# New orders of the pieces on every engine of a vision-tower kernel, and GpSimd's decoding products placed one by one

## The chip, the cores and the metric

One Trainium2 chip, eight cores. The program runs on all of them, each with two of the sixteen images, and no core talks to another. The metric is the device time of the slowest core in microseconds; beside it stands the span that the profiler saw on that core, from its first to its last instruction.

## What is computed

The reference, cut to what matters (shapes for the whole batch; a core has B = 2 images of 192 tokens and 512 channels):

```python
# token mixer: an S4D kernel evaluated at 512 positions
K = 2 * einsum("chn,hnl->chl", C * (exp(dtA) - 1) / A, exp(dtA * ell)).real   # h, 192 x 512
# gated delta rule, 16 heads of 16 (keys) and 32 (values)
qk, vg = xn @ qk_w.T, xn @ vg_w.T
q, k, v = silu(causal_conv4(...))                      # q and k then normalised
beta, g = 2 * sigmoid(...), -exp(A_log) * softplus(...)
S = S * exp(g_t); S = S + k_t (v_t - k_t S) * b_t; o_t = q_t S      # token by token
h = h + (rmsnorm(o) * silu(gate)) @ o_w.T
# feed-forward with FP4 weights, group scales in fp16
h = h + rmsnorm((silu(x2 @ Wg.T) * (x2 @ Wu.T)) @ Wd.T)             # 1408 hidden columns
```

`xn` and `x2` are `h` after a layer norm.

## The kernel before

The 192 tokens of both images are worked on in three chunks `c` of 64 tokens (128 rows). A chunk goes through: `angles`, `params` and `build` (VectorE; `build(c, part)` in eight parts) make a table of complex exponentials in `tab`; `tokens` (TensorE) multiplies it out, `evac` (ScalarE) and `rows_` (VectorE) bring the result into `htok`; `stats` (VectorE), `root` (GpSimd) and `centred` (ScalarE) make the layer norm, `normalise` and `columns` turn it round; `project`, `logits` and `opened` are its projections on TensorE; `taken` and `conv` the convolution, `gates`, `rates_`, `widen`, `spread`, `decays`, `masked`, `norms`, `betas`, `expand` the decays and normed keys; `products` and `relate` give the 16x16 matrices of each block, `invert` inverts them (it ends in `k_inv`, line 895), `turned` and `factors` put them in place; then four steps `s` of `recur` with `solve` and `carry` on VectorE; `squares`, `output` and `attend` end the delta rule (lines 947 to 964). The feed-forward follows: `stats`, `root(c, 1)`, `lifted`, `second`, six pairs `hidden(c, j)` of hidden columns (TensorE line 1318, ScalarE 1276, VectorE 974), `down_first` and `down` (1460, 1468, 1282, 979 to 981).

The first-use setup of the exponentials is made in two ranges `k`, the first chunk and the other two: `widths`, `inverse`, `turns`, `grown`, `weighted` on VectorE, `weights` on GpSimd, `sines` and `powers` on ScalarE.

The packed FP4 weights come as nine pieces `q`: 0 to 3 the first layer, 4 to 8 the second. SyncE loads codes and scales into two buffers in turn (lines 554 to 574); `load(q)` waits until piece q - 2 is decoded by both engines. VectorE's `unpack(q)` (779 to 781) turns the nibbles into FP8 codes, and the product of a tile with its scales is made by GpSimd for the first `POOL_TILES[q]` tiles (`codes`, line 1034) and by VectorE for the rest (`scale`, line 788). `hidden(0, j)` needs the first `NEEDED[j]` pieces, `down_first(0)` six, `down(0)` all nine.

The order of the work is written out by hand, one list for each engine: `sp_order`, `dve_order`, `pool_order`, `act_order`, `pe_order`. Each engine goes through its list in order, and semaphores with constant values hold it back until its inputs are there. Waits that protect a PSUM bank are computed from the lists (`emptied_4`, `emptied_5`, `emptied_6`). ScalarE loads a table whenever a piece needs another set than the one loaded (line 1066).

```python
NEEDED = [1, 2, 3, 3, 4, 4]
POOL_TILES = [4, 4, 1, 1, 1, 1, 0, 0, 0]
def codes(q):                                    # GpSimd
    pool.wait_ge(unpacked, q + 1)
    for tile, value in coded(q)[:POOL_TILES[q]]:
        pool.tensor_tensor(tile, value, scales[:, q % 2, 0:tile.shape[-1]], ALU.mult).then_inc(pool_decoded, 1)
```

## Time and profile before

| what | us |
|---|---|
| median of 3 runs (lowest, highest) | 402.95 (402.52, 405.06) |
| the profiled execution's own time | 403.62 |
| its span on core 5, the slowest | 401.8 |
| spans of the eight cores | 396.9 to 401.8 |
| busy: VectorE / TensorE / ScalarE / GpSimd | 238.6 / 218.5 / 107.0 / 39.4 |

The mean granted clock of TensorE was 0.812 to 0.831 of full speed on the cores. PE in the rows is TensorE, DVE VectorE, ACT ScalarE, POOL GpSimd, SP SyncE; "idle before" names the time that an engine stood before an instruction, and what released it.

### The profile page before, as it was taken

Reading aid. Unit: us, or ns where it says so; the run is one execution under the profiler, and the core shown is the slowest. Engines: PE = TensorE matmul, PEld = TensorE weight load, DVE = VectorE, ACT = ScalarE, POOL = GpSimd, SP = SyncE. Lnnn points to the kernel's source line nnn. Section 1 sums busy time; section 2 is a strip of 40 time slices with the busy share of each in tenths; the row PEclk is TensorE's granted clock in tenths of the full one; section 3 lists DMA queues with packets and bytes.
Section 4 is the critical chain, followed back from the end, with each engine's and each line's share of the span. In section 5 each row is a group of like instructions: output and inputs, shape, how many; then the busy total and the mean of one; then the engine's idle time right before and its main releaser. Section 6 shows DMA issues by size and latency. Waiting matters only on the chain. (4 is left out here: it accounts for less than half of the span.)

```text
span 401.8 us, 8740 instructions; the slowest of 8 cores (396.9 to 401.8 us)
## 1 busy us (share of the span) xinstructions
PE 218.5 (54%) x3684; PEld 177.8 (44%) x3684; DVE 238.6 (59%) x616; ACT 107.0 (27%) x230; POOL 39.4 (10%) x65
## 2 busy tenths in 40 slices
PE   0001108860055629577777395538569077959992
PEld 0000007740044329457766232538549075428960
DVE  5899999985945957247864575974632912230100
...
PEclk9999999895555677968998589858959769997997
...
DMA packets 6968, 10.91 MB, mean 27 GB/s; under 512 B 2192, under 2 KB 3472, under 8 KB 6928
## 3 DMA queue, kind: packets, MB, share of 16 engines
...
HBM read 9.55 MB, written 0.79 MB: 26 GB/s over the span
## 5 line engine op out<-in xcount | busy, mean ns | idle before, releaser
L1318 PE MATMUL ps<-x2T,wgu 128*128 128x128 f32 x528 | 74.3, 309 | 9.0 <-DVE wgu L788 3.4
L1318 PEld LDWEIGHTS ps<-x2T,wgu 128*128 128x128 f32 x528 | 72.0, 223 | 10.7 <-DVE wgu L788 3.6
L974 DVE TENSOR_TENSOR hid<-sg,ps 128x256 f32<-128x256 f32 (+1 forms) x18 | 7.2, 398 | 70.0 <-ACT sg L1276 70.0
L1330 PE MATMUL ps<-tab 128*32 128x32 f32 x384 | 5.8, 228 | 52.0 <-DVE tab L744 52.0
L1330 PEld LDWEIGHTS ps<-tab 128*32 128x32 f32 x384 | 5.1, 140 | 53.3 <-issue 37.3
L1318 PE MATMUL ps<-xT,wqkv 128*128 128x128 f32 x192 | 25.9, 304 | 0.0
L1318 PEld LDWEIGHTS ps<-xT,wqkv 128*128 128x128 f32 x192 | 25.5, 219 | 0.0
L1313 PE MATMUL ps<-consts,xn 128*128 128x128 f32 x24 | 5.8, 385 | 33.0 <-ACT xn L1133 22.7
L1066 ACT ACT_TABLE_LOAD x18 | 23.1, 1283 | 1.0 <-PEq L1479 0.7
L1276 ACT ACTIVATE sg<-ps 128x256 f32<-128x256 f32 (+1 forms) x18 | 6.5, 363 | 61.8 <-PE ps L1318 61.8
L808 DVE SCALAR_TENSOR_TENSOR cv<-cb,consts,cv 128x128 f32<-128x128 f32 x72 | 20.6, 349 | 3.5 <-ACT cv L1163 2.9
L1406 PE MATMUL ps<-arena 32*32 32x32 f32 x256 | 5.2, 222 | 28.9 <-DVE arena L930 24.6
L1460 PE MATMUL ps<-wdn,hid 128*128 128x512 f32 x36 | 18.1, 657 | 2.8 <-DVE wdn L788 2.8
L1313 PEld LDWEIGHTS ps<-consts,xn 128*128 128x128 f32 x24 | 3.7, 191 | 35.5 <-ACT xn L1133 23.4
L1034 POOL TENSOR_TENSOR wgu<-code,scales 128x704 f32<-128x704 fp8e4 x10 | 15.2, 1548 | 37.4 <-DVE code L781 37.4
L1126 ACT ACTIVATE ex<-ps,consts 128x256 f32<-128x256 f32 x12 | 6.9, 678 | 39.4 <-PE ps L1330 39.4
L1406 PEld LDWEIGHTS ps<-arena 32*32 32x32 f32 x256 | 4.0, 132 | 30.0 <-DVE arena L930 25.6
L1318 PE MATMUL ps<-wo,arena 128*128 128x512 f32 x24 | 13.6, 719 | 4.3 <-DVE arena L960 4.3
L1245 ACT ACTIVATE arena<-ps 128x128 f32<-128x128 f32 x12 | 3.3, 277 | 43.5 <-PE ps L1406 43.5
L1468 PE MATMUL ps<-wdn,hid 128*128 128x512 f32 x30 | 13.5, 599 | 0.8 <-issue 0.8
L1044 POOL TENSOR_SCALAR stat<-stat 128x1 f32<-128x1 f32 x6 | 1.3, 222 | 124.1 <-DVE stat L799 124.0
L1318 PE MATMUL ps<-xT,wg 128*128 128x128 f32 x96 | 13.4, 307 | 0.0
...
## 6 DMA issues: line engine op xcount, KB each, us to landing
...
scales<-in_gus SPq DMA_DIRECT2D x32, 22.0 KB, 5.0
...
```

Source lines behind the costliest of these rows:

```text
L808: i = dve.scalar_tensor_tensor(rows(cv[:, m, :]), cb[:, m, :, q:q + TC], taps[:, m, q:q + 1], rows(cv[:, m, :]), ALU.mult, ALU.add)
L974: dve.tensor_tensor(hid[:, m:m + w, :].rearrange("p m r -> p (m r)"), sg[:, n % 2, 0:w * P], ps[:, 4 + n % 2, 2 * P:(2 + w) * P], ALU.mult ...
L1034: pool.tensor_tensor(tile, value, scales[:, q % 2, 0:tile.shape[-1]], ALU.mult).then_inc(pool_decoded, 1)
L1066: act.preload_act_table_set(name)
L1126: i = act.activation(ex[:, :, h, q8].rearrange("p l q -> p q l"), ps[:, 0, :].rearrange("p (q l) -> p q l", l=NB)[:, q8, :], ACT.Copy, sca ...
L1276: act.activation(sg[:, n % 2, 0:w * P], ps[:, 4 + n % 2, 0:w * P], ACT.Silu, scale=FP8_SCALE).then_inc(f_sg, 1)
L1313: i = pe.transpose(dst[:, k * P:(k + 1) * P], src[:, k * P:(k + 1) * P], ident)
L1318: i = pe.matmul(dst, left(k), right(k), start=(k == 0), stop=(k == n - 1))
L1330: i = pe.matmul(ps[32 * s:32 * s + 32, 0, col:col + NB], e[:, 2:4].rearrange("p r e -> p (r e)"), e[:, 0:2].rearrange("p r e -> p (r e)"), ...
L1406: i = pe.matmul(ps[part, 7, P + DV * u:P + DV * u + DV], tri[c][part, NS * u + s, :], resid[part, u, :], start=True, stop=True)
L1460: pe.matmul(ps[:, 6, :], hid[:, k, :], wdn[:, k, :], start=(k == 0), stop=False)
L1468: i = pe.matmul(ps[:, 6, :], hid[:, k, :], wdn[:, k, :], start=False, stop=(k == KF - 1))
```

## The change

The five lists keep the same pieces, except that VectorE's `codes(6)` to `codes(8)` are written as `unpack` and `scale`, that `scale` is cut otherwise, and that GpSimd's `codes` takes a range of tiles, so that each product has a place of its own. SyncE's list is as before. New waits: `params(c)` waits for `g_kb` of the chunk before, `invert` ends with a wait for its own `k_inv`, and `opened` waits for `xT` and for the weights. In `invert` the test for the last product is by a flag instead of by the tile. The diff, with unrolled loops left out and its indentation cut by eight columns:

```diff
+    build(0, 7)
     widths(1)
+    inverse(1)
     rows_(0)
     stats(0, 0)
-    unpack(1)
-    inverse(1)
     turns(1)
     grown(1)
+    weighted(1)
+    angles(1)
+    conv(0, 0)
     logits(0)
-    weighted(1)
+    unpack(0)
     rates_(0)
-    conv(0, 0)
+    conv(0, 1)
+    expand(0)
     masked(0)
-    conv(0, 1)
-    angles(1)
-    expand(0)
     params(1)
     relate(0)
     invert(0)
     factors(0)
     solve(0, 0)
-    build(1, 0)
+    unpack(1)
     carry(0, 0)
     solve(0, 1)
+    build(1, 0)
+    carry(0, 1)
     build(1, 1)
-    carry(0, 1)
     solve(0, 2)
     build(1, 2)
     carry(0, 2)
@@ -238,134 +244,159 @@
     carry(0, 3)
     squares(0)
     output(0)
...
+    build(1, 7)
     attend(0)
     rows_(1)
     stats(1, 0)
+    unpack(2)
+    scale(2, 0, 3)
+    conv(1, 0)
     logits(1)
-    unpack(2)
+    unpack(3)
+    scale(3, 0, 1)
     rates_(1)
-    scale(2, 0, DVE_TILES[2])
     hidden(0, 0)
-    conv(1, 0)
+    scale(3, 1, 2)
+    conv(1, 1)
+    scale(3, 2, 3)
+    unpack(4)
+    scale(4, 0, 1)
     masked(1)
-    conv(1, 1)
     hidden(0, 1)
     expand(1)
-    unpack(3)
+    scale(4, 1, 3)
+    hidden(0, 2)
     relate(1)
-    hidden(0, 2)
     invert(1)
-    scale(3, 0, DVE_TILES[3])
+    factors(1)
+    solve(1, 0)
+    unpack(5)
+    scale(5, 0, 1)
     hidden(0, 3)
-    factors(1)
+    carry(1, 0)
+    angles(2)
+    solve(1, 1)
+    scale(5, 1, 3)
+    unpack(6)
+    carry(1, 1)
+    params(2)
+    solve(1, 2)
+    build(2, 0)
     hidden(0, 4)
-    solve(1, 0)
-    unpack(4)
-    carry(1, 0)
+    carry(1, 2)
+    scale(6, 0, 1)
+    solve(1, 3)
+    unpack(7)
+    scale(7, 0, 1)
+    carry(1, 3)
     hidden(0, 5)
-    solve(1, 1)
-    scale(4, 0, 2)
-    carry(1, 1)
-    solve(1, 2)
-    scale(4, 2, DVE_TILES[4])
-    carry(1, 2)
-    solve(1, 3)
-    unpack(5)
-    carry(1, 3)
-    scale(5, 0, 1)
     squares(1)
-    scale(5, 1, DVE_TILES[5])
     output(1)
-    codes(6)
-    codes(7)
-    codes(8)
-    angles(2)
+    unpack(8)
+    scale(8, 0, 1)
+    build(2, 1)
+    build(2, 2)
+    build(2, 3)
     attend(1)
-    down(0)
-    params(2)
-    for part in range(8):
-        build(2, part)
-    hidden(1, 0)
+    build(2, 4)
+    build(2, 5)
+    build(2, 6)
+    build(2, 7)
     rows_(2)
     stats(2, 0)
+    hidden(1, 0)
     hidden(1, 1)
     logits(2)
     rates_(2)
+    down(0)
     conv(2, 0)
-    masked(2)
     conv(2, 1)
     expand(2)
     hidden(1, 2)
+    hidden(1, 3)
+    masked(2)
     relate(2)
     invert(2)
-    hidden(1, 3)
     factors(2)
     solve(2, 0)
     carry(2, 0)
-    hidden(1, 4)
     solve(2, 1)
     carry(2, 1)
-    hidden(1, 5)
     solve(2, 2)
     carry(2, 2)
     solve(2, 3)
     carry(2, 3)
+    hidden(1, 4)
+    hidden(1, 5)
     squares(2)
     output(2)
...
     weights(1)
     root(0, 0)
-    codes(0)
-    codes(1)
+    codes(0, 0, 1)
+    codes(0, 1, 2)
+    codes(0, 2, 3)
     root(0, 1)
+    codes(0, 3, 4)
     root(1, 0)
-    codes(2)
-    codes(3)
-    codes(4)
-    codes(5)
+    codes(1, 0, 1)
+    codes(1, 1, 2)
+    codes(1, 2, 3)
+    codes(1, 3, 4)
+    codes(2, 0, 1)
+    codes(3, 0, 1)
+    codes(4, 0, 1)
+    codes(5, 0, 1)
     root(1, 1)
+    root(2, 0)
     down(0)
-    root(2, 0)
+    root(2, 1)
     down(1)
-    root(2, 1)
     down(2)
...
+    trig(0)
     sines(0)
-    trig(0)
     powers(0)
     params(0)
     evac(0)
     evac(1)
+    centred(0)
     sines(1)
-    centred(0)
     columns(0)
+    taken(0, 0)
+    trig(1)
+    keys(0)
+    gates(0)
+    taken(0, 1)
+    widen(0)
+    norms(0)
+    decays(0)
     powers(1)
-    gates(0)
-    taken(0, 0)
-    widen(0)
-    decays(0)
-    taken(0, 1)
-    keys(0)
-    norms(0)
-    expand(0)
     values(0)
     opened(0)
-    trig(1)
+    expand(0)
     params(1)
     turned(0)
...
     output(0)
     evac(2)
     evac(3)
@@ -373,134 +404,144 @@
     second(0)
     centred(1)
     columns(1)
+    taken(1, 0)
+    taken(1, 1)
     gates(1)
-    taken(1, 0)
+    keys(1)
+    hidden(0, 0)
     widen(1)
     decays(1)
-    taken(1, 1)
-    hidden(0, 0)
-    keys(1)
     norms(1)
+    values(1)
     hidden(0, 1)
+    hidden(0, 2)
     expand(1)
-    values(1)
-    hidden(0, 2)
+    hidden(0, 3)
+    turned(1)
+    recur(1, 0)
+    params(2)
+    recur(1, 1)
+    trig(2)
     opened(1)
-    turned(1)
-    hidden(0, 3)
+    recur(1, 2)
     hidden(0, 4)
-    recur(1, 0)
     hidden(0, 5)
-    recur(1, 1)
-    recur(1, 2)
     recur(1, 3)
     output(1)
-    trig(2)
     lifted(1)
     down(0)
-    params(2)
+    evac(4)
     second(1)
+    evac(5)
     hidden(1, 0)
-    evac(4)
-    evac(5)
     centred(2)
     hidden(1, 1)
     columns(2)
     gates(2)
     widen(2)
     taken(2, 0)
-    decays(2)
     taken(2, 1)
     keys(2)
     norms(2)
-    expand(2)
-    values(2)
-    opened(2)
+    decays(2)
     hidden(1, 2)
     hidden(1, 3)
     turned(2)
+    values(2)
+    expand(2)
+    opened(2)
     recur(2, 0)
-    hidden(1, 4)
     recur(2, 1)
-    hidden(1, 5)
     recur(2, 2)
     recur(2, 3)
+    hidden(1, 4)
+    hidden(1, 5)
     output(2)
+    lifted(2)
     down(1)
-    lifted(2)
     second(2)
...
     normalise(0)
+    project(0, 0)
     logits(0)
-    project(0, 0)
     project(0, 1)
+    norms(0)
     spread(0)
+    betas(0)
     opened(0)
-    norms(0)
-    betas(0)
     products(0)
...
     attend(0)
     tokens(1, 0)
     tokens(1, 1)
     second(0)
     normalise(1)
-    logits(1)
     project(1, 0)
     project(1, 1)
-    spread(1)
+    logits(1)
     hidden(0, 0)
     norms(1)
+    spread(1)
+    hidden(0, 1)
     betas(1)
-    hidden(0, 1)
+    hidden(0, 2)
     products(1)
-    hidden(0, 2)
+    hidden(0, 3)
     opened(1)
-    hidden(0, 3)
     hidden(0, 4)
     recur(1, 0)
+    recur(1, 1)
     hidden(0, 5)
-    recur(1, 1)
     recur(1, 2)
     recur(1, 3)
+    attend(1)
     down_first(0)
-    attend(1)
     down(0)
     second(1)
-    hidden(1, 0)
     tokens(2, 0)
     tokens(2, 1)
+    hidden(1, 0)
     hidden(1, 1)
     normalise(2)
     logits(2)
     project(2, 0)
     project(2, 1)
+    hidden(1, 2)
+    norms(2)
     spread(2)
-    norms(2)
     betas(2)
+    hidden(1, 3)
     products(2)
+    hidden(1, 4)
+    hidden(1, 5)
     opened(2)
-    hidden(1, 2)
-    hidden(1, 3)
     recur(2, 0)
-    hidden(1, 4)
     recur(2, 1)
-    hidden(1, 5)
     recur(2, 2)
+    recur(2, 3)
     down_first(1)
...
+    hidden(2, 4)
+    hidden(2, 5)
     down_first(2)
     down(2)
 
@@ -716,6 +757,7 @@
         dve.wait_ge(a_pow, (NPOW - 1) * min(2, c + 1))
         dve.wait_ge(a_trig, 4 * (c + 1))
         dve.wait_ge(a_h, 2 * c)
+        dve.wait_ge(g_kb, 2 * c)
         go(dve.tensor_tensor(tab[:, :, 0, 1], power[:, 0, ts], trg[:, 0], ALU.mult))
         go(dve.tensor_tensor(tmp, power[:, 0, ts], power[:, 4, ts], ALU.mult))
         go(dve.tensor_tensor(tab[:, :, 1, 0], power[:, 4, ts], trg[:, 1], ALU.mult))
@@ -887,17 +929,18 @@
             full = [P, size, size, size]
             pr = prod[:, 0:n * size ** 3].rearrange("p (g i j k) -> p g i j k", i=size, j=size, k=size)
             xs = xm[:, 0:n * size ** 2].rearrange("p (g i j) -> p g i j", i=size, j=size)
-            for lhs, rhs, dst in ((ao, ta, xs), (tb, xs, to)):
+            for last, lhs, rhs, dst in ((False, ao, ta, xs), (True, tb, xs, to)):
                 for g in range(n):
                     go(dve.tensor_tensor(pr[:, g], lhs[:, g].unsqueeze(2).to_broadcast(full), rhs[:, g].rearrange("p k j -> p j k").unsqueeze(1).to_broadcast(full), ALU.mult))
                 settle()
                 for g in range(n):
                     i = dve.tensor_reduce(dst[:, g], pr[:, g], X, ALU.add)
-                    if size == 8 and dst is to:
+                    if size == 8 and last:
                         i.then_inc(k_inv, 1)
                     else:
                         go(i)
                 settle()
+        dve.wait_ge(k_inv, c + 1)
 
     def factors(c):
 
@@ -1027,10 +1070,10 @@
         then(pool.tensor_tensor(wi, wi, m2, ALU.subtract))
         ready()
 
-    def codes(q):
+    def codes(q, first_, last_):
 
         pool.wait_ge(unpacked, q + 1)
-        for tile, value in coded(q)[:POOL_TILES[q]]:
+        for tile, value in coded(q)[first_:last_]:
             pool.tensor_tensor(tile, value, scales[:, q % 2, 0:tile.shape[-1]], ALU.mult).then_inc(pool_decoded, 1)
 
     count = [0]
@@ -1350,6 +1393,8 @@
 
     def opened(c):
         emptied_6("opened", c)
+        pe.wait_ge(b_xT, 2 * (c + 1))
+        pe.wait_ge(weights_in, 16 * WEIGHTS)
         for m in range(KC):
             i = product(ps[:, 6, m * P:(m + 1) * P], lambda k: wg[:, k, m * P:(m + 1) * P], lambda k: xT[:, k, :])
         i.then_inc(b_gp, 1)
```

## Rows read from the trace of the kernel before

**Rows 1.** The profile's page, parts 1 and 2.

```profile
span 401.8 us, 8740 instructions; the slowest of 8 cores (396.9 to 401.8 us)
...
PE 218.5 (54%) x3684; PEld 177.8 (44%) x3684; DVE 238.6 (59%) x616; ACT 107.0 (27%) x230; POOL 39.4 (10%) x65
...
PEclk9999999895555677968998589858959769997997
```

**Rows 2.** The waits of VectorE and of TensorE: total us, times, longest.

```profile
DVE hid L974 <- ACT sg L1276: 70.0, 15, 10.8
...
PE ps L1406 <- DVE arena L930: 37.7, 12, 20.8
```

**Rows 3.** Stretches: length; busy of PE, PEld, DVE, ACT, POOL; clock; DMA.

```profile
42.70:97.06 54.36, 22.48 (x282) 20.48 (x282) 46.37 (x117) 22.48 (x49) 18.15 (x19) 0.91 0.12 21
97.06:148.83 51.77, 20.22 (x748) 14.23 (x749) 38.09 (x88) 10.99 (x23) 2.09 (x6) 0.57 0.01 2
148.83:206.22 57.39, 42.37 (x442) 39.37 (x442) 35.63 (x98) 18.34 (x39) 3.06 (x2) 0.85 0.08 14
206.22:231.78 25.56, 14.24 (x627) 11.63 (x628) 12.25 (x31) 5.07 (x10) 2.30 (x2) 0.71 0.12 27
231.78:276.61 44.83, 27.82 (x225) 19.05 (x223) 32.94 (x65) 8.88 (x21) 2.65 (x7) 0.79 0.10 20
276.61:322.78 46.17, 27.54 (x346) 24.98 (x346) 25.20 (x85) 19.03 (x38) 0.00 (x0) 0.81 0.00 1
322.78:352.99 30.21, 25.57 (x678) 18.37 (x678) 6.59 (x19) 4.17 (x10) 0.00 (x0) 0.89 0.01 3
363.00:394.25 31.25, 31.24 (x198) 25.63 (x198) 2.39 (x6) 3.45 (x7) 0.00 (x0) 0.94 0.00 1
```

**Rows 4.** Timeline of VectorE, 50 to 95 us: start, us, instruction, idle before.

```profile
50.63 0.55 DVE L779 TENSOR_SCALAR code<-code,shift 128x704 int32<-128x704 int32 x1
...
52.71 0.29 DVE L640 SCALAR_TENSOR_TENSOR wdn<-wdn 128x128 f32<-128x128 f32 x1
...
94.57 0.27 DVE L719 TENSOR_TENSOR tab<-power,angle 128x64 f32<-128x64 f32 x1 [5.72 <-issue]
```

**Rows 5.** Timeline of GpSimd, whole span.

```profile
54.07 0.45 POOL L1014 TENSOR_TENSOR wdn<-wdn 128x128 f32<-128x128 f32 x1 [36.63 <-DVE wdn L641]
...
60.58 12.15 POOL L1034 TENSOR_TENSOR wgu<-code,scales 128x704 f32<-128x704 fp8e4 x8
...
155.41 1.53 POOL L1034 TENSOR_TENSOR wgu<-code,scales 128x704 f32<-128x704 fp8e4 x1 [7.47 <-DVE code L781]
```

**Rows 6.** Timeline of VectorE, one line in chunks 1 and 2.

```profile
155.44 1.52 DVE L831 SCALAR_TENSOR_TENSOR arena<-arena 128x16 f32<-128x16 f32 x1
...
280.54 0.17 DVE L831 SCALAR_TENSOR_TENSOR arena<-arena 128x16 f32<-128x16 f32 x1
```

**Rows 7.** Timeline of SyncE's queue, and the page's part 6.

```profile
66.80 0.47 SPq L562 DMA_DIRECT2D code<-in_gup  x1
67.31 1.95 SPq L565 DMA_DIRECT2D scales<-in_gus  x4
...
scales<-in_gus SPq DMA_DIRECT2D x32, 22.0 KB, 5.0
```

**Rows 8.** Timeline of VectorE, two waits for `hidden`.

```profile
167.69 0.42 DVE L974 TENSOR_TENSOR hid<-sg,ps 128x256 f32<-128x256 f32 x1 [7.47 <-ACT sg L1276]
...
308.72 0.42 DVE L974 TENSOR_TENSOR hid<-sg,ps 128x256 f32<-128x256 f32 x1 [10.44 <-ACT sg L1276]
```

**Rows 9.** Timeline of TensorE, chunk 2.

```profile
325.67 5.61 PE L1318 MATMUL ps<-x2T,wgu 128*128 128x128 f32 x32
...
340.34 5.42 PE L1460 MATMUL ps<-wdn,hid 128*128 128x512 f32 x12
...
353.04 3.70 PE L1318 MATMUL ps<-wo,arena 128*128 128x512 f32 x8
```

**Rows 10.** The page, part 5: ScalarE's table loads.

```profile
L1066 ACT ACT_TABLE_LOAD x18 | 23.1, 1283 | 1.0 <-PEq L1479 0.7
```

More of the change, by code:

```diff
@@ L240, in dve_order @@
             output(0)
-            for part in range(4, 8):
-                build(1, part)
+            build(1, 4)
+            build(1, 5)
+            build(1, 6)
+            build(1, 7)
             attend(0)
@@ L314, in dve_order @@
             carry(2, 3)
+            hidden(1, 4)
+            hidden(1, 5)
             squares(2)
             output(2)
+            attend(2)
+            hidden(2, 0)
+            hidden(2, 1)
+            hidden(2, 2)
             down(1)
-            attend(2)
-            for j in range(6):
-                hidden(2, j)
+            hidden(2, 3)
+            hidden(2, 4)
+            hidden(2, 5)
             down(2)
```

41 lines of the change are left out of this document (28 added, 13 removed).

## The prediction

> **What bounds the kernel now.** I read the profile's first part, then the waits, then the timelines of all engines side by side. No engine is full: VectorE works 238.6 us of a span of 401.8 us, TensorE 218.5, ScalarE 107.0, GpSimd 39.4 [rows 1]. The waits show what the rest is: VectorE stood 70.0 us in front of the products of `hidden`, and TensorE 37.7 us in front of the recurrence's second product, for VectorE [rows 2]. So the bound is the order in which each in-order engine meets the others, and a change of orders can be worth much. The table of stretches [rows 3] cuts the span where the chain passes: 54.4 us to the first `relate`, 51.8 to the second chunk's `normalise`, 57.4 to its first `solve`, 25.6 through its recurrence and `output`, 44.8 to the third `normalise`, 46.2 to its first `solve`, 30.2 through that recurrence, 10.0 to the start of the last `hidden` at 363.0, and 38.8 of tail. VectorE is busy 46.4 of the first 54.4 us, but only 35.6 of 57.4, 12.3 of 25.6, 25.2 of 46.2 and 6.6 of 30.2 later. I replayed the new orders by hand against these stretches, with the durations of the same instructions.
>
> **Stretch 1, to `relate(0)`.** Old: VectorE is the bound and ends in a wait of 5.72 us ahead of `params(1)`, while ScalarE loads tables and does `trig(1)` late [rows 4]. New: ScalarE does `trig(1)` right after `taken(0, 0)`, and the chunk needs two table loads instead of four; I count 16 in the whole kernel instead of 18, 1.28 us each [rows 10]. The wait goes (-5.7). `unpack(1)`, 2.1 us from its first instruction at 50.63 to the next piece at 52.71 [rows 4], moves behind `solve(0, 0)` (-2.1). `inverse(1)` comes ahead of `rows_(0)`, so that GpSimd's `weights(1)`, which waited 36.6 us for it [rows 5], and `root(0, 0)` behind it are done some 7 us sooner; TensorE's projections are then not late for the convolution. Last, GpSimd's eight products of pieces 0 and 1 ran 60.58 to 72.73 [rows 5] beside VectorE's two-operand work. What such a meeting costs: an operation on 16 columns took 1.52 us where GpSimd's product of 1.53 us ran, and 0.17 us elsewhere [rows 5, 6], so 1.35 us. Over the eight I take 1.1 each, as operations that read PSUM slip through between. In the new order only three of the eight stand in this stretch (-5.5). What is late next is TensorE: `opened(0)` stands ahead of `products(0)` there, and holds it until about 82.5. Worked through, `relate(0)` starts at 83.5 instead of 97.06: -13.5 us. If no contention is saved it is -8.
>
> The Trainium skill, GPSIMD Engine Reference, section Specifications, says that GpSimd shares its SBUF interfaces with VectorE and that they contend where a VectorE instruction has two SBUF inputs. The pair of rows agrees. By that rule alone, the products now placed beside `scale`, whose operands both lie in SBUF, would each cost their full 1.5 us, so the saving above would shrink by some 2 us and nothing more.
>
> **Stretch 2, to `normalise(1)`.** `unpack(1)` and `build(1, 0)`, `build(1, 1)` one place later lengthen the first two steps of the recurrence by 0.4 and 0.75 us; a product of GpSimd (piece 0's fourth tile, queued behind `root(0, 1)`) meets `rows_(1)`. +1.3 us (bounds 0 and +3). `normalise(1)` at 136.6 instead of 148.8.
>
> **Stretch 3, to `solve(1, 0)`.** Here is the dangerous edit. `unpack(2)` now stands ahead of `conv(1, 0)`, and its load can start only when GpSimd has finished piece 0, about 133. A load's issues take 2 x (0.47 + 1.95) = 4.8 us, then it lands: 2 to 5 us more [rows 7]. I take 7 in all (SyncE has nothing else in flight), 10 is the other end. So VectorE stands until 140, with SyncE, ScalarE and TensorE still at the projections, and `conv(1, 0)`, ready at 144, starts at 145.6. In the old order it came only after `hidden(0, 0)`, for which VectorE had stood 7.47 us until 167.69 [rows 8]. From 140 on VectorE is the bound: its old 35.6 us, plus `unpack(4)` and `scale(4)` (3.5), less two `hidden` (0.8), plus 1.6 more of contention with pieces 2 to 4, plus the gaps between dependent instructions and the wait for `turned` (2.4) is 42.3. `solve(1, 0)` at 182.3 instead of 206.2: the stretch is 45.7, not 57.4 (-11.7; with the slow load and its successor +6).
>
> **Stretch 4, recurrence and `output` of chunk 1.** VectorE had 13.3 us idle. It now gets `angles(2)`, `params(2)`, `build(2, 0)`, pieces 5 to 7. Between `solve` and `carry` some 2 us are free, and the pieces put there take 1.9 to 2.9; those between `carry` and `solve` find 1 us and take 2.5 or less. Step by step I get 24.1 us against 25.6 (-1.5): the pieces come for nearly nothing because TensorE's `hidden(0, 3)` to `hidden(0, 5)` are mostly already done. Bounds: 22 and 30. The new wait of `params(2)` for `g_kb` and those of `opened` for `b_xT` and the weights are met long before; `k_inv` at the end of `invert` adds one hand-over, which `factors` had anyway. I cost all four at nothing, at most 0.2 us for each chunk.
>
> **Stretch 5, to `normalise(2)`.** What left it from VectorE: two of three code pieces (4.5) with their waits for loads, `angles(2)`, `params(2)`, `build(2, 0)`, and `down(0)`, which stalled in place for ScalarE and GpSimd. Old 44.8, new: `attend(1)`, `down_first(0)`, `down(0)` on TensorE to about 16 us after `output`, then `second(1)`, `tokens`, `hidden(1, 0)`, `hidden(1, 1)`: 26.7 (-18.1; bounds -12 and -20). VectorE's `build(2, 1)` to `build(2, 7)` run beside it.
>
> **Stretch 6, to `solve(2, 0)`.** VectorE stood 10.44 us for `hidden(1, 2)` before `relate(2)` [rows 8]. TensorE now does it straight after `project`. `hidden(1, 3)` stands before `products(2)` and costs 2.8 there; `hidden(1, 4)`, `hidden(1, 5)` and `opened(2)`, 10.6 us, lie beside `relate` and `invert` (13.7), where TensorE was idle. -7.9.
>
> **Stretch 7, recurrence of chunk 2 to `output`.** Out of it go `hidden(1, 4)` (5.6 us), `hidden(1, 5)` and `down_first(1)` (5.4) [rows 9]. `down_first(1)` now runs while `output(2)` is worked out, `hidden` on ScalarE ahead of the table load costs 0.5. 18.7 instead of 30.2 (-11.5).
>
> **Stretch 8 and the tail.** `attend(2)` (3.7 us [rows 9]) now comes ahead of `down(1)`, which lies beside VectorE's statistics and the root: +0.3. The last `hidden` and `down` are unchanged, 38.8 us.
>
> **Sum.** -13.5 +1.3 -11.7 -1.5 -18.1 -7.9 -11.5 +0.3 = -62.6, a span of 339.2. A replay leaves out stalls: the profile of before shows TensorE idle with nothing to wait for inside recurrences, 0.5 to 3.4 us a time. I add 5 us: 344.2. The profiled execution took 403.62 us where the span was 401.8, and the median of the runs is 402.95: +1.8 and -0.7 give 345.
>
> **Rivals.**
> (a) The loads and the stuffed recurrence bound chunk 1. For it: `unpack(2)` and `unpack(3)` wait for loads that start 66 us later than before; against: they then land before VectorE comes to piece 3. Price: +3 for each late load of pieces 2 and 3, +6 for recurrence, +6 if stretch 5 gives only 12, and +5 more stalls: 368.
> (b) The orders only exchange one wait for another after the first chunk: ScalarE or TensorE meets VectorE late as before, and of 49 us after `normalise(1)` only a third comes: 345 + 33 = 378.
> (c) Slower than before: the clock. TensorE's granted clock is 0.5 (1.2 GHz) in slices where it had been idle or waiting, and 0.94 in the last `hidden` [rows 1, 3]. If the denser order leaves it at 0.5 from chunk 1 on, as under a limit, the tail's 31.2 us become 59 (+27), and the projections, `attend`, `hidden` and `down` that lie on the path before it, some 45 us at 0.85, become 77 (+32): 404, slower by little. It decides if the clock stays at 0.5 in nearly all the long blocks. Against it: in the densest stretch the clock is highest.
>
> **Chances.** Forecast (335 to 358) 0.68; (a) 0.18; (b) 0.10; (c) 0.04. The range, 332 to 370, leaves out 0.2. Faster by over 1% 0.95, within 1% (about what a measurement of this kernel can tell) 0.02, slower 0.03.
>
> **What would show it.** `relate(0)` starting near 83, `normalise(1)` near 137, `solve(1, 0)` near 184, `normalise(2)` near 235, the last `hidden` near 305; VectorE's wait for `hidden` down from 70 to under 30 us, most of it in the tail; VectorE standing near 140 for a load; 16 table loads. I am wrong if VectorE waits over 5 us for a load in chunk 1, if a step of the recurrence of chunk 1 takes over 8 us, or if the clock in the last `hidden` is under 0.8.

## The result, and the profile after

The changed kernel takes 345.19 us (median of 4 runs, 343.09 to 345.95); the kernel before, on the same chip, 403.81 us (402.52 to 405.06). The ratio is 0.854, with an interval of 0.8488 to 0.8592: 14.6% faster. In a few executions the cores of one die run at a lower clock and take longer; comparisons here leave those out, and where most runs of a batch were of that kind, undisturbed cores are compared instead.

The profiled execution took 344.51 us, its slowest core's span 342.7 us (401.8 before). From the page's parts 1, 2 and 5:

```profile
span 342.7 us, 8743 instructions; the slowest of 8 cores (337.0 to 342.7 us)
...
PE 209.9 (61%) x3684; PEld 171.2 (50%) x3684; DVE 237.9 (69%) x616; ACT 103.2 (30%) x228; POOL 42.7 (12%) x65
...
PEclk9999999967655567696997565999999755899997
...
L1109 ACT ACT_TABLE_LOAD x16 | 20.5, 1283 | 1.0 <-PEq L1524 0.7
```

VectorE's work is the same (237.9 us against 238.6), so nearly all of the 59.1 us by which the span is shorter is time in which it stood still. TensorE's 3684 matmuls take 209.9 us instead of 218.5 [rows 1]. There are 16 table loads instead of 18 [rows 10]. The same view of waits as [rows 2], of VectorE:

```profile
DVE hid L1017 <- ACT sg L1319: 25.1, 8, 8.5
...
DVE htok L1007 <- PE ps L1361: 6.9, 1, 6.9
...
DVE code L821 <- DMA scales<-in_gus: 5.2, 1, 5.2
```

The wait for `hidden` fell from 70.0 to 25.1 us. Two waits have grown: VectorE stood 1.4 us for `attend` in the kernel before and stands 6.9 us for `attend(2)` now, and 2.4 us for code loads, all of the second layer, have become 5.2 us for one of the first. The stretches, cut at the same places as [rows 3], with the same columns:

```profile
42.70:85.17 42.47, 22.02 (x250) 20.36 (x250) 38.75 (x110) 18.53 (x45) 11.33 (x14) 0.88 0.00 1
85.17:137.99 52.82, 20.72 (x780) 14.61 (x780) 41.18 (x91) 11.91 (x26) 4.49 (x8) 0.60 0.04 8
137.99:184.80 46.81, 39.77 (x442) 37.87 (x442) 42.09 (x103) 17.43 (x36) 11.40 (x7) 0.86 0.21 43
184.80:209.65 24.85, 13.92 (x624) 12.29 (x624) 21.05 (x55) 7.35 (x22) 1.67 (x1) 0.57 0.13 35
209.65:235.80 26.15, 24.80 (x226) 15.62 (x227) 20.59 (x34) 7.26 (x11) 2.09 (x6) 0.90 0.01 2
235.80:271.62 35.82, 30.02 (x396) 28.27 (x394) 26.15 (x87) 18.82 (x38) 0.55 (x1) 0.97 0.03 9
271.62:293.05 21.43, 15.30 (x613) 11.37 (x614) 6.67 (x19) 3.99 (x11) 0.00 (x0) 0.50 0.02 4
293.05:305.76 12.71, 11.85 (x31) 5.12 (x29) 1.57 (x4) 2.55 (x5) 1.05 (x3) 0.98 0.00 0
305.76:335.12 29.36, 29.36 (x198) 23.75 (x198) 3.21 (x8) 3.44 (x7) 0.55 (x1) 1.00 0.04 10
```

Read the first and the third number of each row: VectorE is now busy 42.1 of 46.8 us in the third stretch (35.6 of 57.4 before) and 21.1 of 24.9 in the fourth (12.3 of 25.6). The clock column stands at 0.50 in the recurrence of chunk 2, which is 1.2 GHz, and at 1.00 in the last `hidden` (0.94 before). Against the prediction:

| stretch | before | predicted | after | missed by |
|---|---|---|---|---|
| 1, to `relate(0)` | 97.1 | 83.5 | 85.2 | +1.7 |
| 2, to `normalise(1)` | 51.8 | 53.1 | 52.8 | -0.3 |
| 3, to `solve(1, 0)` | 57.4 | 45.7 | 46.8 | +1.1 |
| 4, recurrence, `output` of chunk 1 | 25.6 | 24.1 | 24.9 | +0.8 |
| 5, to `normalise(2)` | 44.8 | 26.7 | 26.15 | -0.55 |
| 6, to `solve(2, 0)` | 46.2 | 38.3 | 35.8 | -2.5 |
| 7, recurrence, `output` of chunk 2 | 30.2 | 18.7 | 21.4 | +2.7 |
| 8, to the last `hidden` | 10.0 | 10.3 | 12.7 | +2.4 |
| tail | 38.8 | 38.8 | 36.9 | -1.9 |

The terms summed to 339.2 us and the span is 342.7. The forecast had added 5 us for stalls, in no stretch of their own, and these cover the difference: 345 was forecast for the time, 345.19 came.

The steps behind these numbers are in the timeline of VectorE (start, us, instruction, idle before):

```profile
70.97 1.12 DVE L872 TENSOR_SCALAR arena<-arena 128x16 f32<-128x16 f32 x1 [0.51 <-ACT arena L1249]
...
73.62 1.44 DVE L876 TENSOR_SCALAR arena<-arena 128x16 f32<-128x16 f32 x1
...
85.17 1.14 DVE L908 SCALAR_TENSOR_TENSOR scr<-ps,consts,arena 128x256 f32<-128x256 f32 x2 [1.25 <-PE ps L1437]
```

```profile
140.90 1.01 DVE L821 TENSOR_SCALAR code<-code,shift 128x704 int32<-128x704 int32 x1 [5.21 <-DMA scales<-in_gus]
141.94 1.72 DVE L822 TENSOR_SCALAR scr<-code 128x704 int32<-128x704 int32 x1
...
144.62 3.83 DVE L830 TENSOR_TENSOR wgu<-code,scales 128x704 f32<-128x704 fp8e4 x3
```

```profile
284.91 0.29 DVE L973 TENSOR_TENSOR arena<-ps,tab 128x128 f32<-128x128 f32 x1 [2.06 <-PE ps L1446]
...
288.10 0.29 DVE L984 TENSOR_TENSOR arena<-ps,arena 128x128 f32<-128x128 f32 x1 [2.70 <-issue]
```

```profile
299.99 0.69 DVE L1007 TENSOR_TENSOR htok<-htok,ps 128x512 f32<-128x512 f32 x1 [6.93 <-PE ps L1361]
```

GpSimd and SyncE's queue beside the second of these:

```profile
70.55 4.48 POOL L1077 TENSOR_TENSOR wgu<-code,scales 128x704 f32<-128x704 fp8e4 x3 [16.57 <-DVE code L823]
...
132.32 1.52 POOL L1077 TENSOR_TENSOR wgu<-code,scales 128x704 f32<-128x704 fp8e4 x1
...
137.05 6.22 POOL L1077 TENSOR_TENSOR wgu<-code,scales 128x704 f32<-128x704 fp8e4 x4
144.66 2.23 POOL L1077 TENSOR_TENSOR wgu<-code,scales 128x704 f32<-128x704 fp8e4 x1 [1.39 <-DVE code L823]
...
165.04 1.66 POOL L1077 TENSOR_TENSOR wdn<-code,scales 128x512 f32<-128x512 fp8e4 x1 [8.10 <-DVE code L823]
```

```profile
133.93 0.47 SPq L603 DMA_DIRECT2D code<-in_gup  x1
```

And TensorE, a string of small matmuls in the recurrence of chunk 2 and the end (the first row is of the kernel before, the others of the changed kernel):

```profile
331.21 0.45 PE L1401 MATMUL ps<-arena,tab 32*32 32x32 f32 x32
```

```profile
270.38 0.65 PE L1446 MATMUL ps<-arena,tab 32*32 32x32 f32 x32 [3.54 <-ACT tab L1273]
...
288.79 7.73 PE L1505 MATMUL ps<-wdn,hid 128*128 128x512 f32 x12
296.35 3.60 PE L1361 MATMUL ps<-wo,arena 128*128 128x512 f32 x8
...
305.76 19.92 PE L1361 MATMUL ps<-x2T,wgu 128*128 128x128 f32 x176 [0.69 <-ACT x2T L1310]
```

Piece 0's fourth product ends at 133.84, the load's first issue is at 133.93, and `unpack(2)` starts at 140.90: 7.0 us, the value taken. Its two `TENSOR_SCALAR`, beside piece 1's four products, take 1.01 and 1.72 us; the same pair takes 0.55 and 0.53 without GpSimd. At 70.97 and 73.62, beside GpSimd's products, two instructions on 16 columns take 1.12 and 1.44 us where the lone form of [rows 6] took 0.17.

### The profile page after: what moved, and what is told of

Its sections match the earlier page's. It is cut to its first block, busy times and chain, and to the rows that moved or that the text cites. A ratio compares the mean times of both kernels' runs of the same rounds, so it can differ in the third digit from the quotient of the medians.

```text
span 342.7 us, 8743 instructions; the slowest of 8 cores (337.0 to 342.7 us)
## 1 busy us (share of the span) xinstructions
PE 209.9 (61%) x3684; PEld 171.2 (50%) x3684; DVE 237.9 (69%) x616; ACT 103.2 (30%) x228; POOL 42.7 (12%) x65
## 3 DMA queue, kind: packets, MB, share of 16 engines
q1 hardware_dynamic: 6928, 10.35, 12.5%
## 4 chain that ended last, share of the span: by engine, by line
DVE 50%; PE 26%; issue 12%; ACT 5%; DMA 2%; SPq 1%; POOL 1%; DVEq 0%; POOLq 0%; ACTq 0%
PE ps L1361 12%; DVE tab L786 4%; DVE scr L784 3%; DVE scr L934 3%; DVE cv L850 3%; DVE ps L783 3%; PE ps L1451 2%; PE ps L1505 2%; PE ps L1456 2%; PE ps L1467 2%; DVE wgu L830 2%; PE ps L1466 1%; DVE arena L937 1%; DVE scr L937 1%; PE ps L1446 1%
## 5 line engine op out<-in xcount | busy, mean ns | idle before, releaser
L1361 PE MATMUL ps<-x2T,wgu 128*128 128x128 f32 x528 | 64.9, 285 | 1.5 <-ACT cb L1203 0.8
L1361 PEld LDWEIGHTS ps<-x2T,wgu 128*128 128x128 f32 x528 | 63.3, 201 | 2.2 <-ACT cb L1203 1.0
L1361 PEld LDWEIGHTS ps<-xT,wqkv 128*128 128x128 f32 x192 | 25.6, 219 | 2.3 <-ACT xT L1185 2.3
L1017 DVE TENSOR_TENSOR hid<-sg,ps 128x256 f32<-128x256 f32 (+1 forms) x18 | 7.0, 396 | 25.3 <-ACT sg L1319 25.1
L850 DVE SCALAR_TENSOR_TENSOR cv<-cb,consts,cv 128x128 f32<-128x128 f32 x72 | 20.6, 346 | 1.3 <-ACT cv L1206 0.9
L1361 PE MATMUL ps<-wo,arena 128*128 128x512 f32 x24 | 16.0, 828 | 8.6 <-DVE arena L1003 8.6
L1077 POOL TENSOR_TENSOR wgu<-code,scales 128x704 f32<-128x704 fp8e4 x10 | 16.7, 1688 | 25.8 <-DVE code L823 25.8
L1451 PEld LDWEIGHTS ps<-arena 32*32 32x32 f32 x256 | 4.2, 142 | 23.8 <-DVE arena L973 22.3
L1361 PEld LDWEIGHTS ps<-wo,arena 128*128 128x128 f32 x24 | 6.2, 271 | 16.8 <-DVE arena L1003 8.9
```

Source lines behind the costliest of these rows:

```text
L850: i = dve.scalar_tensor_tensor(rows(cv[:, m, :]), cb[:, m, :, q:q + TC], taps[:, m, q:q + 1], rows(cv[:, m, :]), ALU.mult, ALU.add)
L1361: i = pe.matmul(dst, left(k), right(k), start=(k == 0), stop=(k == n - 1))
L1451: i = pe.matmul(ps[part, 7, P + DV * u:P + DV * u + DV], tri[c][part, NS * u + s, :], resid[part, u, :], start=True, stop=True)
```

## The experiments

Twelve runs followed, in three batches. Stretches are those of the table above, in the same order; those of an experiment are read at the end of ScalarE's scaling, up to 0.3 us ahead of `normalise`. The table has the changed kernel's slowest and fastest core by this measure, and one core of each kernel that undoes or adds a part; the number in brackets is that core's span. Bold is the stretch that an edit was meant to move.

| kernel, core | 1 | 2 | 3 | 4 | 5 | 6 | 7 | 8 | tail |
|---|---|---|---|---|---|---|---|---|---|
| changed, core 7 (342.7) | 85.2 | 52.8 | 46.9 | 24.8 | 25.8 | 36.2 | 21.4 | 12.7 | 37.0 |
| changed, core 1 (337.0) | 83.3 | 52.3 | 46.9 | 24.4 | 25.4 | 36.2 | 20.6 | 11.1 | 37.0 |
| e2, core 0 (346.8) | 84.0 | 52.1 | 46.9 | 24.4 | 26.2 | 36.1 | **29.2** | 11.1 | 36.9 |
| e3, core 0 (355.9) | 84.7 | 52.2 | 46.9 | **22.1** | **41.9** | **38.1** | 20.8 | 12.4 | 36.9 |
| e4, core 7 (349.6) | 85.5 | 52.5 | 46.9 | 25.2 | 25.8 | 36.2 | 22.0 | **17.1** | **38.5** |
| e5, core 4 (342.6) | 85.3 | 52.1 | **48.3** | 24.7 | 25.4 | 36.1 | 21.2 | 12.6 | 37.0 |
| e6, core 4 (338.4) | 84.6 | 52.4 | **45.5** | 23.8 | 25.5 | 36.2 | 20.9 | 12.8 | 36.9 |
| e8, core 7 (341.2) | **83.9** | 52.4 | 46.8 | 24.7 | 25.8 | 36.1 | 21.8 | 12.5 | 37.0 |
| f1, core 6 (338.4) | 85.6 | 52.7 | **42.5** | 24.3 | 25.8 | 36.2 | 21.8 | 12.5 | 37.0 |
| f2, core 0 (340.0) | 85.3 | 53.9 | **45.3** | 23.8 | 25.4 | 36.1 | 21.0 | 12.1 | 37.0 |

### The four waits alone (e1)

```diff
+                dve.wait_ge(g_kb, 2 * c)
+                dve.wait_ge(k_inv, c + 1)
+                pe.wait_ge(b_xT, 2 * (c + 1))
+                pe.wait_ge(weights_in, 16 * WEIGHTS)
```

in `params`, at the end of `invert`, and two in `opened`.

> The kernel before with only the four waits (and the flag in invert) added. Theory: they are met long before they are reached, or stand where a wait of the same length stood already; the time stays within 0.3% of before (402 to 404 us). Rival (the freer order pays for its waits): each chunk loses a hand-over at params, at the end of invert and at opened, 0.2 to 0.5 us each, 2 to 4 us in all, 0.5 to 1% slower.

404.35 us, against 403.45 of the kernel before in this batch, from one run each. Over all cores of the batch with a clock of 0.80 or more the mean spans are 399.4 us (22 cores) and 399.0 (36), with a standard error of 0.4 and 0.3. No gain or loss is shown, and the rival's 2 to 4 us fell.

### `hidden(1, 4)`, `hidden(1, 5)`, `down_first(1)` back into chunk 2's recurrence (e2)

```diff
@@ pe_order @@
             products(2)
-            hidden(1, 4)
-            hidden(1, 5)
             opened(2)
             recur(2, 0)
+            hidden(1, 4)
             recur(2, 1)
+            hidden(1, 5)
             recur(2, 2)
-            recur(2, 3)
             down_first(1)
+            recur(2, 3)
             attend(2)
```

with `hidden(1, 4)` and `hidden(1, 5)` moved the same way on ScalarE and VectorE.

> The changed kernel with hidden(1, 4), hidden(1, 5) and down_first(1) put back into the recurrence of chunk 2 on TensorE, VectorE and ScalarE, where the kernel before has them. Theory: the stretch from solve(2, 0) to the end of output(2) was 30.2 us before and is 21.4 us in the changed kernel; with the three pieces back it is 29 to 31, of which down_first gives back the 3 us by which attend(2) now waits behind it, and TensorE idles 6 us more beside invert; the whole is 5 to 8 us longer than the changed kernel, 350 to 353 us. Rival (the recurrence was not held up by them, the gain of this stretch came from elsewhere): within 1.5 us of the changed kernel.

Median 362.2 us. It is read from cores 0 and 1 (clock 0.837 and 0.829; the other six are under 0.79): spans of 346.8 and 351.1 against 337.0 to 342.7 of the changed kernel. Stretch 7 is 29.2 and 32.3 us instead of 20.6 to 21.4. TensorE there (core 0):

```profile
272.43 4.94 PE L1361 MATMUL ps<-x2T,wgu 128*128 128x128 f32 x32
...
286.07 5.42 PE L1505 MATMUL ps<-wdn,hid 128*128 128x512 f32 x12
...
298.77 5.32 PE L1361 MATMUL ps<-wo,arena 128*128 128x512 f32 x8 [4.44 <-DVE arena L1003]
```

The three blocks stand in the path of the recurrence again, as [rows 9] showed them. On core 0 this costs 8 us. Core 1 has 3 us more, with a granted clock of 0.76 in the stretch against 0.85, so not all of its 12 us need be the edit's. The expectation was also that `attend(2)`, no longer behind `down_first(1)`, would give 3 us back. It gives little: stretch 8 is 11.1 us, and the changed kernel has 11.1 to 12.9. `attend(2)` now comes first behind the recurrence, its clock is 0.69, and it takes 5.32 us instead of 3.60. Whichever block follows the small matmuls pays for the low clock.

### Pieces 6 and 7 and chunk 2's first table parts back behind `output(1)` (e3)

```diff
@@ dve_order @@
             carry(1, 0)
-            angles(2)
             solve(1, 1)
             scale(5, 1, 3)
-            unpack(6)
             carry(1, 1)
-            params(2)
             solve(1, 2)
-            build(2, 0)
...
             output(1)
+            unpack(6)
+            scale(6, 0, 1)
+            unpack(7)
+            scale(7, 0, 1)
             unpack(8)
             scale(8, 0, 1)
+            angles(2)
+            params(2)
+            build(2, 0)
```

with `trig(2)` and `params(2)` behind `output(1)` on ScalarE.

> The changed kernel with the pieces that VectorE now does inside the recurrence of chunk 1 (unpack and scale of pieces 6 and 7, angles(2), params(2), build(2, 0), some 11.4 us of work) put back behind output(1), and ScalarE's trig(2) and params(2) with them. Theory: they come nearly free inside the recurrence; moved out, stretch 4 gets 2 to 4 us shorter and stretch 5 10 to 12 us longer, the whole 7 to 10 us slower than the changed kernel, 352 to 355 us. Rival (they stretch the recurrence by as much as they save later): within 2 us of the changed kernel, with a recurrence shorter by 8 or more.

Median 360.44 us; cores 0 and 1 (clock 0.815 and 0.823) have 355.9 and 353.6 us. The recurrence gets some 2 us shorter (22.1 and 22.9 instead of 24.4 to 24.8), so the stuffing costs that much there; stretch 5 gets 16 us longer and stretch 6 1 to 2 us. Against the changed kernel's mean of 339.5 us the two are 14 and 16 us longer, where 7 to 10 were expected: the saving in the recurrence was as forecast, the price behind it was under-sized. VectorE of core 0:

```profile
213.30 0.48 DVE L821 TENSOR_SCALAR code<-code,shift 128x512 int32<-128x512 int32 x1 [2.81 <-DMA scales<-in_dns]
...
219.99 0.27 DVE L761 TENSOR_TENSOR tab<-power,angle 128x64 f32<-128x64 f32 x1 [1.56 <-ACT angle L1137]
```

The moved work alone is 11.5 us (two pieces of 2.3, the angles 2.8, the parameters 2.4, `build(2, 0)` 1.7), and two waits come with it, 2.81 us for the last load and 1.56 us for ScalarE's angles. Taken back alone, this move returns 16 of the 18.7 us that stretch 5 gained. The later `down(0)`, which the prediction names too, was not tried by itself.

### `down(1)` back ahead of `attend(2)` (e4)

```diff
@@ pe_order @@
             down_first(1)
-            attend(2)
             down(1)
+            attend(2)
@@ pool_order @@
             down(0)
-            root(2, 1)
             down(1)
+            root(2, 1)
```

with `down(1)` ahead of `lifted(2)` on ScalarE and behind `output(2)` on VectorE.

> The changed kernel with down(1) put back ahead of attend(2) on every engine. Theory: in the changed kernel down(1) lies beside VectorE's statistics, the root and lifted(2); ahead of attend(2) its 4.5 us stand on the path, since down_first(1) already ends after output(2); and TensorE then idles before second(2), so that the last hidden starts at the lower clock: 4 to 7 us slower than the changed kernel, 349 to 352 us. Rival (attend(2) waits for output(2) anyway): within 1 us.

Median 353.75 us; core 7, at a clock of 0.818 against 0.824 of the changed kernel's core 7, is 6.9 us longer, the upper end of what was expected. It has stretch 8 at 17.1 us (+4.4 to +6.0) and a tail of 38.5 (+1.5). TensorE then stands idle for 4.46 us before the last chunk's transposes, and the tail is at a lower clock (the wait, and the window of the tail with the columns of the stretches):

```profile
309.38 1.11 PE L1356 MATMUL ps<-consts,xn 128*128 128x128 f32 x4 [4.46 <-ACT xn L1305]
```

```profile
311.18:340.00 28.82, 28.82 (x194) 24.67 (x195) 2.40 (x6) 3.45 (x7) 0.00 (x0) 0.95 0.01 1
```

The clock of the tail is 0.95 again, against 1.00 of the changed kernel and 0.94 in [rows 3]. So 1.5 of the tail's 1.9 us, forecast as unchanged, belong to this edit.

### Piece 0's fourth product ahead of `root(0, 1)` (e5)

```diff
@@ pool_order @@
             codes(0, 2, 3)
-            root(0, 1)
             codes(0, 3, 4)
+            root(0, 1)
             root(1, 0)
```

> The changed kernel with GpSimd's product of piece 0's fourth tile ahead of root(0, 1) instead of behind it. Load 2 then starts near 77 us instead of 134. Theory: VectorE's wait of 5.2 us for the load near 141 goes, unpack(2) and scale(2) run right after stats(1, 0), and conv(1, 0) starts when ScalarE's taps are there, near 146.5 instead of 148.4: 1.5 to 3 us faster than the changed kernel, less up to 1.2 us for the fourth product beside conv(0, 1). Rival (the load was hidden behind project and taken): within 0.5 us or slower by the fourth product's contention.

344.29 us (344.0 to 346.82), ratio 0.8546 (0.8491 to 0.8601): no gain. Load 2 started 57 us earlier and `unpack(2)` no longer waited, but stretch 3 is 46.9 us on the mean of the eight cores, as in the changed kernel. There it is 46.8 to 47.0 on every core; here it is 46.1 to 48.3, and core 4 is the longest. GpSimd and VectorE of core 4:

```profile
136.49 9.42 POOL L1077 TENSOR_TENSOR wgu<-code,scales 128x704 f32<-128x704 fp8e4 x5
```

```profile
134.35 0.56 DVE L821 TENSOR_SCALAR code<-code,shift 128x704 int32<-128x704 int32 x1
...
136.42 5.14 DVE L830 TENSOR_TENSOR wgu<-code,scales 128x704 f32<-128x704 fp8e4 x3
146.12 3.58 DVE L850 SCALAR_TENSOR_TENSOR cv<-cb,consts,cv 128x128 f32<-128x128 f32 x12 [4.55 <-ACT cv L1206]
...
153.44 0.59 DVE L821 TENSOR_SCALAR code<-code,shift 128x704 int32<-128x704 int32 x1 [2.94 <-DMA scales<-in_gus]
```

Behind the wait for the load stood another: `conv(1, 0)` now waits 4.55 us for ScalarE's taps, and 4.2 to 5.5 us on the eight cores. This is the rival's mechanism. GpSimd's five products take 1.88 us each and the three of `scale` 1.71 each beside them, but VectorE's part of that falls into this wait and costs nothing there. What differs between the cores is `unpack(3)`: it waits up to 2.94 us for its own load on six of them, as piece 1, which that load follows, is decoded no sooner than before. On the two cores without this wait the stretch is 46.1 and 46.2. The theory fell, the rival held: the wait for load 2 is a symptom.

### Pieces 2 to 5 wholly on VectorE (e6)

```diff
-POOL_TILES = [4, 4, 1, 1, 1, 1, 0, 0, 0]
+POOL_TILES = [4, 4, 0, 0, 0, 0, 0, 0, 0]
-            scale(2, 0, 3)
+            scale(2, 0, 4)
...
-            codes(2, 0, 1)
-            codes(3, 0, 1)
-            codes(4, 0, 1)
-            codes(5, 0, 1)
```

> The changed kernel with the one GpSimd tile of each of pieces 2 to 5 given to VectorE. VectorE gets 2 x 0.88 + 2 x 0.69 = 3.1 us more work. Theory (contention): the four products cost VectorE 1.3 + 1.3 + 1.0 + 0.3 us in stretched operations beside them, so the two about cancel: -1 to +0.5 us against the changed kernel. Rival (the products are free for VectorE, and the stretched operations are something else): +3 us.

340.86 us (340.23 to 345.93), ratio 0.8442 (0.8394 to 0.8491); mean span of the cores 337.8 against 339.5 us. VectorE does four more products (some 3 us) and the kernel is no slower, rather 2 us faster, a little beyond the theory; the rival's +3 us fell. The intervals of this ratio and the changed kernel's just overlap, but stretch 3 is 45.5 to 45.7 us on all eight cores, against 46.8 to 47.0. So dividing pieces 2 to 5 between the engines brings nothing and costs 1.3 us in that stretch.

### The kernel before, with piece 1's products behind `root(1, 0)` (e7)

```diff
@@ pool_order @@
             codes(0)
-            codes(1)
             root(0, 1)
             root(1, 0)
+            codes(1)
```

> The kernel before with GpSimd's four products of piece 1 moved behind root(1, 0), nothing else. VectorE's work beside GpSimd in the first stretch shrinks. Theory of the sum (1.1 us of VectorE's time for each product that leaves): relate(0) starts 4.4 us sooner, 399 us. Rival (that stretch ended in a wait of 5.7 us for ScalarE, so VectorE's saving is swallowed by it): relate(0) within 1.5 us of 97.1, and the time within 0.4% of before.

400.59 us (399.24 to 401.51), ratio 0.9931 (0.9907 to 0.9955); `relate(0)` starts at 93.7 instead of 97.06 us on core 5, and 3.0 us sooner on the mean of the eight cores. VectorE of core 5:

```profile
91.19 0.27 DVE L719 TENSOR_TENSOR tab<-power,angle 128x64 f32<-128x64 f32 x1 [5.72 <-issue]
```

The wait of 5.72 us is as long as in [rows 4] and comes 3.4 us sooner, so it did not swallow the saving: the rival fell. Four products beside VectorE cost it 3.0 to 3.4 us, 0.76 to 0.85 each; 1.1 were taken.

### `products(0)` ahead of `opened(0)` (e8), and the changed kernel again (f3)

```diff
@@ pe_order @@
             betas(0)
-            opened(0)
             products(0)
+            opened(0)
```

> The changed kernel with TensorE's products(0) ahead of opened(0). Theory: VectorE's wait of 1.25 us ahead of relate(0) goes, since opened(0) held products(0) back; relate(0) starts near 84, and the whole is 1 to 1.5 us faster. Rival: ScalarE's opened(0) and expand(0) come later by as much and hold something of the first recurrence: within 0.5 us.

> The changed kernel itself, as the reference on this chip for the three beside it: 343 to 346 us, median of its cores' spans 338.5 to 340.

342.65 us (341.12 to 344.11), ratio 0.8494 (0.8427 to 0.8562); the changed kernel in the same batch 347.72 us (345.85 to 348.54), ratio 0.8614 (0.855 to 0.8679), above the 343 to 346 expected. The 5 us between them are not this edit: in the profile of f3 four cores (clock 0.800 to 0.805) are some 2 us longer in each of stretches 5 and 6, which the edit doesn't touch. What it does is seen in stretch 1: in the changed kernel's first profile the three cores with a clock of 0.823 or 0.824 reach `relate(0)` at 84.8 to 85.2 us and the others at 83.3 to 84.3; on core 7 `opened(0)` takes 5.34 us, on core 1 3.85. With `products(0)` first all eight cores are at 83.4 to 84.4 and the wait is gone: 0.9 us between the latest cores of the two, 0.3 on the mean. Nothing is shown elsewhere, and whether the whole is 1 to 1.5 us faster can't be read from these runs.

### The kernel before with the new first chunk only (e9)

```diff
@@ dve_order @@
             widths(1)
+            inverse(1)
             rows_(0)
             stats(0, 0)
-            unpack(1)
-            inverse(1)
...
             solve(0, 0)
-            build(1, 0)
+            unpack(1)
             carry(0, 0)
...
@@ act_order @@
             taken(0, 0)
-            widen(0)
-            decays(0)
-            taken(0, 1)
+            trig(1)
...
@@ pool_order @@
-            codes(1)
             root(0, 1)
             root(1, 0)
+            codes(1)
```

with the changed kernel's lists for all four engines up to chunk 0's recurrence, and the four waits.

> The kernel before with the new lists of all engines for the first chunk only (up to output(0)), GpSimd's products of piece 1 behind root(1, 0), and the four waits. Theory (the stretches add up): relate(0) near 85, normalise(1) near 138, and the rest as before: 11 us less than before, 391 to 393 us. Rival (what the first chunk gains is given back, since the loads of pieces 2 and 3 start later or VectorE meets TensorE's hidden as late as before): under 6 us less.

393.27 us (391.95 to 395.24), ratio 0.975 (0.969 to 0.9811). `relate(0)` is at 85.2 us on core 2, and the mean span is 388.9 us against 399.3. On four cores of each kernel the later stretches lie within 0.8 us of the same ranges, the third at its upper end (59.4 to 59.8 us against 57.4 to 59.2). So some 10 us of the first chunk's 12 stand by themselves, and the third stretch stays long without its own new order.

### Loads early, products only where VectorE has room (f1), and nearly no products (f2)

```diff
@@ f1, pool_order and dve_order @@
+            codes(0, 3, 4)
+            codes(1, 0, 4)
             root(0, 1)
...
             unpack(2)
-            scale(2, 0, 3)
+            scale(2, 0, 4)
+            unpack(3)
+            scale(3, 0, 4)
             conv(1, 0)
@@ f2, dve_order @@
             stats(1, 0)
+            scale(1, 0, 4)
             unpack(2)
```

Both have `products(0)` first, as e8; f1 has all of GpSimd's products of pieces 0 and 1 before `root(0, 1)` and none of 2 to 5, as e6; f2 has GpSimd's products of piece 0 only.

> The changed kernel with GpSimd's products of pieces 0 and 1 done before root(0, 1) (piece 1 then beside the first recurrence), pieces 2 to 5 decoded by VectorE alone, unpack and scale of pieces 2 and 3 both ahead of conv(1, 0), and products(0) ahead of opened(0). Theory: loads 2 and 3 are there before VectorE comes to them, so its 5.2 us before load 2 and part of the wait for ScalarE's taps are filled with decoding, and no GpSimd product stands beside scale: the stretch from normalise(1) to solve(1, 0) falls from 46.9 to 42 us, the first recurrence grows by 1 to 3 us from piece 1's products beside build, relate(0) is 1.2 us sooner: 336 to 339 us. Rival (TensorE and ScalarE bound that stretch once VectorE doesn't): 44 to 46 us for it, and 340 or more.

> The changed kernel with GpSimd left only the four products of piece 0, all before root(0, 1); VectorE decodes all the rest (7 tiles of 0.88 us or 0.69 us more than in the kernel without GpSimd in pieces 2 to 5: piece 1's four, 3.5 us), piece 1's tiles in the place where VectorE had waited 5.2 us for load 2; products(0) ahead of opened(0). Theory: GpSimd's help is worth nothing here, as VectorE idles at that place anyway: the stretch is 43 to 44.5 us, the whole 337 to 340 us, within 2 us of the other one. Rival (VectorE is short of time there, GpSimd's four tiles matter): 3 us or more behind it.

f1: 339.92 us (337.89 to 344.79), ratio 0.841 (0.8334 to 0.8487), spans 333.3 to 338.4: the fastest. f2: 342.14 us (341.59 to 355.43), ratio 0.848 (0.8409 to 0.8551), spans 337.4 to 340.0. The intervals of the two overlap, so their order is read from the spans (means 335.5 and 338.4); the changed kernel beside them (f3) has 347.72 us and a mean of 341.0. VectorE of f1, core 0:

```profile
135.43 0.55 DVE L812 TENSOR_SCALAR code<-code,shift 128x704 int32<-128x704 int32 x1
...
137.50 3.30 DVE L821 TENSOR_TENSOR wgu<-code,scales 128x704 f32<-128x704 fp8e4 x4
...
142.82 3.29 DVE L821 TENSOR_TENSOR wgu<-code,scales 128x704 f32<-128x704 fp8e4 x4
147.05 3.58 DVE L841 SCALAR_TENSOR_TENSOR cv<-cb,consts,cv 128x128 f32<-128x128 f32 x12 [0.94 <-ACT cv L1197]
```

Two pieces are decoded before ScalarE's taps are there: both loads have landed, nothing runs beside `scale` (four in 3.30 us, 0.82 each), and the wait ahead of `conv` is 0.94 us instead of e5's 4.55. Stretch 3 is 41.9 us on the mean of the cores instead of 46.9, as forecast; the time of 339.92 us is 1 us above the forecast 336 to 339. `relate(0)` was forecast sooner and is later: stretch 1 is 85.4 instead of 84.3, and there the fourth product of piece 0 now runs beside VectorE. f1 changes several things at once. e6 alone, with GpSimd out of pieces 2 to 5, gives 1.3 of the 5 us, and the early load 2 alone (e5) nothing; the rest comes with piece 3 loaded early and decoded in that place. f2 has load 2 early and nothing beside `scale`, but puts piece 1's four products (3.3 us) on VectorE in this stretch: 44.8 us, 2.9 us behind f1 where at most 2 were forecast. So GpSimd's help with piece 1 is worth having, and the shares of the causes within f1 stay open.

## Why the prediction was right, and where its steps were off

The mechanism was right: no engine was full, the waits sat between in-order queues, and each stretch came out within 2.7 us. Undoing a part returns the time in stretches 5 (e3), 7 (e2) and the tail (e4), and the first chunk's gain stands alone (e9). For stretches 3 and 6 no run undoes the new order; there the cause is read from the waits and is not shown by an experiment. Point by point:

- **Stretch 1** (-13.5 forecast, -11.9 measured). The wait of 5.72 us went, two table loads went, and the contention saved is 0.76 to 0.85 us for each product (e7), not 1.1: for the 5 products that left, 1.3 to 1.7 us less. What ends last on core 7 is the hand-over to TensorE: VectorE is done at 83.9 us, and `opened(0)` held `products(0)` to 83.8 us and not 82.5. It took 5.34 us there and 3.85 on core 1, whose mean clock is higher (e8).
- **Stretch 2** (+1.3, +1.0). As worked out.
- **Stretch 3** (-11.7, -10.6). The wait for load 2, called the dangerous edit, came as forecast: 7.0 us from issue to use, VectorE standing until 140.9 where 140 was forecast. Contention was under-sized: 1.6 us were taken for pieces 2 to 4, but piece 1's four products, queued behind `root(1, 0)`, also met `unpack(2)` (1.01 and 1.72 us instead of 0.55 and 0.53), and piece 2's met `scale` (3 tiles in 3.8 us from 144.62, against 2.5 undisturbed). `conv(1, 0)` started at 148.37 where 145.6 was forecast. The old wait of 7.47 us for `hidden(0, 0)` is gone.
- **Stretch 4** (-1.5, -0.7). The stuffed pieces cost some 2 us (e3), not nearly nothing; the longest step takes 7.4 us.
- **Stretch 5** (-18.1, -18.7). As worked out; e3 gives 16 of it back with one move.
- **Stretch 6** (-7.9, -10.4). Too careful: 2.8 us were put down for `hidden(1, 3)` ahead of `products(2)`, and VectorE's last wait ahead of `relate(2)` is 1.28 us, at 257.02; TensorE, busy 30.0 of 35.8 us, had a granted clock of 0.97 there against 0.81 [rows 3]. How much of the 2.5 us is the clock, no run separates.
- **Stretch 7** (-11.5, -8.8). The blocks taken out are worth 8 us or more (e2), so the step holds, but what is left is slower than replayed. Without the large blocks the granted clock in the stretch is 0.50 instead of 0.89, and a string of 32 small matmuls takes 0.65 us (270.38) where it took 0.45 in the kernel before (331.21). Three such strings in each of the last three steps make 1.8 of the 2.7 us, an estimate from these two rows. VectorE waits 2.1 to 2.7 us in the hand-overs shown, the longest with no releaser in the profile.
- **Stretch 8** (+0.3, +2.7). The mis-sized term: `down_first(1)`, 5.42 us in [rows 9], took 7.73 us, since it now comes right behind the recurrence and starts at the low clock; on core 1 it took 6.18 us, and there the stretch is 11.1. `attend(2)` was late by that, and VectorE stood 6.93 us for it. Moving the block away again would not have helped much, as `attend(2)` then pays (e2).
- **Tail** (0, -1.9). Missed: TensorE has no gap of over 0.7 us ahead of the last `hidden`, which takes 19.92 us at a clock of 1.00 instead of 21.79 at 0.94. e4 brings the gap and 1.5 us of it back.
- **The four waits** (0 to 0.2 us a chunk). e1: 0.4 us in all on the mean of the cores, within its error of nothing.

The prediction's signs came as named, from `relate(0)` at 85.2 us (near 83) to the last `hidden` at 305.8 (near 305), with 16 table loads. But one of its signs of being wrong came too: VectorE waited 5.21 us for a load in chunk 1, and over 5 was named. The sign was badly set, as the forecast itself had VectorE standing until 140 us for that load, and taking the wait away changed nothing by itself (e5).

The rivals: (a) of late loads and a stuffed recurrence is there in small: 5.2 us of waiting, whose removal alone brings nothing (e5), and 2 us in the recurrence (e3). (b), one wait exchanged for another, fell (its 49 us after `normalise(1)` are 50.4 by the prediction's own terms): the wait for `hidden` is down to 25.1 us, of which 20.9 lie in the last `hidden` (six waits of 8.50, 3.15, 3.15, 1.67, 3.15 and 1.26). (c), the clock, fell as a whole: it is 1.00 in the last `hidden`. It is real in one place, 0.50 in stretch 7, and costs some 2 us there and 2.3 in the block behind it.

The total came closer than the steps: stretches 1, 3, 4, 7 and 8 took 8.7 us more than forecast (1.7 + 1.1 + 0.8 + 2.7 + 2.4), the others 5.3 less (0.3 + 0.55 + 2.5 + 1.9), and the allowance carried the rest. The mechanism and the sizes of the stretches are the prediction's own; that the sum met the median within 0.2 us is luck, as misses of both signs and an allowance of round 5 us met in it.
